# The order of the prologue of a fused attention and FFN kernel: weight blocks, low halves and statistics

## What was changed

The first weight block is loaded ahead of the tokens' tiles, which follow in pairs after blocks 0 and 1. All 16 low halves of the weight blocks go to VectorE; GpSimd does none. The order on VectorE is set so that statistics and bias sums stand between the low halves; the bias sums of blocks 4 to 7 come after the last low half, alternating with the first low halves of NW. Within a block of the seven tiles, the order is by product (high by high for all tiles, then high by low, then low by high), and each product waits only for the half it reads. The three `row` matmuls of chunk 3 move from behind blocks 1 to 3 into tile 7, and the bias column sums from ahead of tile 7 to ahead of tile 10. The statistics of chunk 2 (`bn` 4 to 7, `stats` 1, `dg` 2) leave the prologue for the timetable of the FFN; chunk 2's rows move behind the second projection group of chunk 3 and chunk 1's rows behind the second of chunk 2. The last four of the eight weight staging buffers and some token buffers have other addresses.

```diff
@@ -53,18 +53,16 @@
 
 GROUPS = []
 for _J in (3, 2, 1, 0):
-    if _J == 3:
-        GROUPS += [("R", 2, _r) for _r in range(3)]
     GROUPS.append(("C", _J, 0))
     for _i in range(ND):
         GROUPS.append(("B", _J, _i))
+        if _J >= 2 and _i == 1:
+            GROUPS += [("R", _J - 1, _r) for _r in range(3)]
     for _c in range(_J, 4):
         for _jj in range(4):
             GROUPS.append(("S", 4 * _J + _jj, _c))
         if (_J, _c) == (1, 1):
             GROUPS += [("R", 0, _r) for _r in range(3)]
-    if _J == 3:
-        GROUPS += [("R", 1, _r) for _r in range(3)]
 _vg = [("V", _j, _h) for _j in range(16) for _h in range(2)]
 GROUPS += _vg[:2] + [("X", 0, 0)] + _vg[2:] + [("Z", 0, 0)]
 for _c in range(4):
@@ -143,7 +141,7 @@
 PROD = {}
 for _p in range(8, 32):
     _q, _r = divmod(_p, 8)
-    PROD[_p] = (0, 4 + 20 * _r, gend("R", 1, 2) + 4 + 25 * _r, gend("R", 0, 2) + 4 + 14 * _r)[_q]
+    PROD[_p] = (0, gend("R", 2, 2) + 3 + 16 * _r, gend("R", 1, 2) + 4 + 21 * _r, gend("R", 0, 2) + 4 + 14 * _r)[_q]
 
 EXP0 = (gend("X", 0, 0) + 12) // 16 * 16 + 8.5
 WV0 = gend("B", 0, 7) + 6
@@ -221,8 +219,9 @@
     for q, (kind, a, b) in enumerate(GROUPS):
         t = GEND[q] + 2
         if kind == "R":
-            if b == 0 and a < 2:
-                extra.append((max(GEND[q - 1] - 7, PROD[15] + 10 if a == 1 else 513), "dg", a))
+            if b == 0:
+                due = (513, PROD[15] + 10, 0)[a]
+                extra.append((max(GEND[q - 1] - 7, due), "dg", a))
         elif kind == "B":
             extra.append((t + 2, "blo", (a, b)))
         elif kind == "S":
@@ -231,9 +230,10 @@
             extra.append((t, "vadd", (a, b)))
         elif kind == "O":
             extra.append((t - 1, "oev", a * ND + b))
-    for u in range(8, 16):
-        sp.append((4 + 8 * (u - 8), "xnat", u))
-        extra.append((20 + 8 * (u - 8), "bn", u))
+    for u in range(4, 16):
+        t = 0.1 if u < 8 else 50 + 8 * (u - 8)
+        sp.append((t, "xnat", u))
+        extra.append((t + (0 if u < 8 else 14), "bn", u))
     for kt in range(ND):
         t = WV0 + 20 * kt
         sp.append((max(WV0, t - 30), "wvld", kt))
@@ -290,12 +290,13 @@
                 sp.append((ld + 0.2, "hfld", u))
                 pool.append((ld + 8, "ht", u))
                 sp.append((at["oev", u] + 1.5, "ost", u))
-    for i, name in enumerate(("stA", "sqrt", "stB", "sqrt", "stC")):
-        t = at["bn", 15] + 4 + 4 * i
-        if name == "sqrt":
-            act.append((t, "sqrt", 4 + i // 2))
-        else:
-            dve.append((t, name, 2))
+    for r, u in ((1, 7), (2, 15)):
+        for i, name in enumerate(("stA", "sqrt", "stB", "sqrt", "stC")):
+            t = at["bn", u] + 0.5 + r * i
+            if name == "sqrt":
+                act.append((t + 0.3, "sqrt", 2 * r + i // 2))
+            else:
+                dve.append((t, name, r))
     sp.append((gend("S", 3, 3) + 7, "bvld", 0))
     for m in range(40):
         t = exp_at(m)
@@ -390,12 +391,12 @@
     W_AT = [R_AT[0], R_AT[1], R_AT[2], BB_AT]
     WQT = [sb(f"WQT{i}", W_AT[i], [128, ND, D], BF16) for i in range(2)]
     WKT = [sb(f"WKT{i}", W_AT[2 + i], [128, ND, D], BF16) for i in range(2)]
-    WST = [sb(f"WST{i}", (R_AT[4] if i < 4 else MW_AT) + 4096 * i, [128, D], F32) for i in range(8)]
+    W_ST = [R_AT[4] + 4096 * i for i in range(4)] + [H_AT + 8192, H_AT + 12288, YP_AT, Y_AT]
+    WST = [sb(f"WST{i}", W_ST[i], [128, D], F32) for i in range(8)]
     QST = [[sb(f"QST{a}{i}", R_AT[4] + 8192 * a + 4096 * i, [128, D], I32) for i in range(2)]
            for a in range(2)]
 
-    XN_AT = ([MW_AT + 4096 * i for i in range(4)] + [YP_AT, Y_AT] * 2
-             + [R_AT[1] + 4096 * i for i in range(4)] * 2)
+    XN_AT = [MW_AT + 4096 * i for i in range(4)] + [R_AT[1] + 4096 * i for i in range(4)] * 3
     XNAT = [sb(f"XNAT{i}", XN_AT[i], [128, D], F32) for i in range(16)]
     ACQ = [sb(f"ACQ{i}", H_AT + 4096 * i, [128, D], F32) for i in range(2)]
 
@@ -500,14 +501,14 @@
     a_c, a_b, a_s, a_neg = sem("a_c"), sem("a_b"), sem("a_s"), sem("a_neg")
     a_ex, a_ph, a_wv, a_v = sem("a_ex"), sem("a_ph"), sem("a_wv"), sem("a_v")
 
-    v_set, v_wq, v_ac, v_bn, v_st = sem("v_set"), sem("v_wq"), sem("v_ac"), sem("v_bn"), sem("v_st")
+    v_set, v_wl, v_ac, v_bn, v_st = sem("v_set"), sem("v_wl"), sem("v_ac"), sem("v_bn"), sem("v_st")
     v_n, v_xu, v_xn = sem("v_n"), sem("v_xu"), sem("v_xn")
     v_col, v_dg = sem("v_col"), sem("v_dg")
     v_f1, v_f2, v_b, v_mx, v_gm = sem("v_f1"), sem("v_f2"), sem("v_b"), sem("v_mx"), sem("v_gm")
     v_wv, v_v, v_zs, v_rz, v_o, v_oz = (sem("v_wv"), sem("v_v"), sem("v_zs"), sem("v_rz"),
                                         sem("v_o"), sem("v_oz"))
 
-    g_wk, g_wq, g_hl, g_hs, g_xl = sem("g_wk"), sem("g_wq"), sem("g_hl"), sem("g_hs"), sem("g_xl")
+    g_hl, g_hs, g_xl = sem("g_hl"), sem("g_hs"), sem("g_xl")
     g_yl, g_acc, g_hx = sem("g_yl"), sem("g_acc"), sem("g_hx")
     g_mask, g_gm, g_v, g_pl, g_ht, g_oz = (sem("g_mask"), sem("g_gm"), sem("g_v"), sem("g_pl"),
                                            sem("g_ht"), sem("g_oz"))
@@ -552,21 +553,21 @@
     def prog_pe(tensor):
         w = Waits(tensor)
 
+        def n_mm(t, ec, a, b):
+
+            kt, hf = divmod(t, 2)
+            w.wait_ge(a_wq, ec + 1)
+            w.wait_ge(a_wk, ec + 1)
+            w.wait_ge(v_wl, 2 * ec + b + 2 * a)
+            return tensor.matmul(PB[MBANK[t]][:], WKT[a][:, ec, kt * 128:kt * 128 + 128],
+                                 WQT[b][:, ec, hf * CW:hf * CW + CW],
+                                 start=(ec == 0 and (a, b) == (0, 0)),
+                                 stop=(ec == ND - 1 and (a, b) == (1, 0)))
+
         def n_tile(t, ecs):
-            kt, hf = divmod(t, 2)
             for ec in ecs:
-                w.wait_ge(a_wq, ec + 1)
-                w.wait_ge(a_wk, ec + 1)
-                if ec % 2 == 0:
-                    w.wait_ge(v_wq, ec // 2 + 1)
-                else:
-                    w.wait_ge(g_wq, ec // 2 + 1)
-                w.wait_ge(g_wk, ec + 1)
                 for a, b in PAIRS:
-                    i = tensor.matmul(PB[MBANK[t]][:], WKT[a][:, ec, kt * 128:kt * 128 + 128],
-                                      WQT[b][:, ec, hf * CW:hf * CW + CW],
-                                      start=(ec == 0 and (a, b) == (0, 0)),
-                                      stop=(ec == ND - 1 and (a, b) == (1, 0)))
+                    i = n_mm(t, ec, a, b)
             return i
 
         def row(c, r, ps):
@@ -576,25 +577,32 @@
             return tensor.matmul(ps[:], ONES[:], ROWS[c][:, r, :], start=True, stop=True)
 
         for ec in range(ND):
-            for t in range(7):
-                i = n_tile(t, [ec])
-                if ec == ND - 1:
-                    i.then_inc(p_n, 1)
-            if 1 <= ec < 4:
-                w.wait_ge(a_row, ec - 1)
-                row(3, ec - 1, PB[7]).then_inc(p_row, 1)
-
-        w.wait_ge(v_ac, 2 * ND)
-        w.wait_ge(a_row, 3)
-        for b in range(2):
-            for i8 in range(ND):
-                i = tensor.matmul(PB[7][:, b * 8 + i8:b * 8 + i8 + 1], ACQ[b][:, i8 * 128:i8 * 128 + 128],
-                                  ONES[:, 0:1], start=True, stop=True)
-        i.then_inc(p_rc, 1)
-        for t in range(7, 16):
+            for a, b in PAIRS:
+                for t in range(7):
+                    i = n_mm(t, ec, a, b)
+                    if ec == ND - 1 and (a, b) == (1, 0):
+                        i.then_inc(p_n, 1)
+        w.wait_ge(v_n, MFREE[7])
+        for r, ecs in enumerate((range(0, 3), range(3, 6), range(6, ND))):
+            i = n_tile(7, ecs)
+            if r == 2:
+                i.then_inc(p_n, 1)
+            w.wait_ge(a_row, r)
+            row(3, r, PB[7]).then_inc(p_row, 1)
+        for t in range(8, 16):
+            w.wait_ge(v_n, MFREE[t])
+            if t == 10:
+
+                w.wait_ge(v_ac, 2 * ND)
+                w.wait_ge(a_row, 3)
+                for b in range(2):
+                    for i8 in range(ND):
+                        i = tensor.matmul(PB[7][:, b * 8 + i8:b * 8 + i8 + 1],
+                                          ACQ[b][:, i8 * 128:i8 * 128 + 128], ONES[:, 0:1],
+                                          start=True, stop=True)
+                i.then_inc(p_rc, 1)
             if t == 15:
                 w.wait_ge(a_rc, 1)
-            w.wait_ge(v_n, MFREE[t])
             n_tile(t, range(ND)).then_inc(p_n, 1)
 
         def ffn_free(n):
@@ -817,7 +824,6 @@
         def f1(n):
             kind, ci, k, g = tile_of(n)
             K = ci * NF + k
-            w.wait_ge(v_bn, 16)
             w.wait_ge(a_sf, K - 1)
             w.wait_ge(p_f, n + 1)
             scalar.activation(YP[K % 2][:], PB[ffn_bank(n)][:], AF.Identity, scale=S1[:, k * 8:k * 8 + 1],
@@ -906,16 +912,17 @@
             w.wait_ge(v_v, v + 1)
             scalar.activation(VT[j][:, 0, h * CW:h * CW + CW], VF[v % 2][:], AF.Copy).then_inc(a_v, 1)
 
```

(98 more changed lines are left out.)

## The program it belongs to

```python
B, T, D, F, G = 8, 2048, 1024, 4096, 128
xn = (x - mean(x)) / sqrt(var(x) + 1e-5)                 # per row
# attention: one softmax over the whole lower triangle of each batch element
q, k, v = xn @ Wq + bq, xn @ Wk + bk, xn @ Wv + bv
s = where(causal, (q @ k.T) / 32, -1e30)
e = exp(s - s.max(axis=(-2, -1)))
attn = (e / e.sum(axis=(-2, -1))) @ v
# FFN with its own layer norm and int weights, scaled by groups of 128
h = (xn - mean(xn)) / sqrt(var(xn) + 1e-5) * gamma + beta
y = silu(h @ dequant(fc1_q, fc1_scales) + fc1_bias)
z = y @ dequant(fc2_q, fc2_scales) + fc2_bias
out = x + attn + xn + 0.5 * z
```

## Where the time went without the edit

| | us |
|---|---|
| median of 3 runs | 1778.74 |
| lowest run | 1777.91 |
| the profiled execution's own time | 1781.32 |
| span of its slowest core (core 3) | 1779.8 |
| spans of its 8 cores | 1762.4 to 1779.8 |
| TensorE busy (matmul), core 3 | 1692.5 (95%) |
| VectorE busy | 1295.9 (73%) |
| ScalarE busy | 906.9 (51%) |
| GpSimd busy | 1086.6 (61%) |

### Its profile

The page is one execution under the profiler, slowest core; times in us unless marked ns, Lnnn a source line. Parts: engine busy times, 40 slices in busy tenths (PEclk is TensorE's granted clock), DMA queues, the critical chain, the costliest instruction groups (busy, mean ns, idle before and its releaser), DMA issues.

```text
span 1779.8 us, 31846 instructions; the slowest of 8 cores (1762.4 to 1779.8 us)
## 1 busy us (share of the span) xinstructions
PE 1692.5 (95%) x8028; PEld 783.9 (44%) x8028; DVE 1295.9 (73%) x1809; ACT 906.9 (51%) x1399; POOL 1086.6 (61%) x885
## 2 busy tenths in 40 slices
PE   3898989999999999999999999999996799999998
PEld 1443434444445444444444444444443344444443
DVE  6778988887667897778766776766774676676665
ACT  1345766666554554444543788885442233333333
POOL 2553667677445685555554677776665576666666
PEclk9899999999999999999999999999998899999999
DMA  7517655555434341132225333343127464333222
GB/s 211 165 60 224 196 159 166 164 172 177 143 113 162 120 137 60 36 109 92 83 72 163 101 122 116 116 134 101 36 82 221 154 201 157 100 109 107 76 92 101
DMA packets 115277, 227.42 MB, mean 128 GB/s; under 512 B 14496, under 2 KB 21664, under 8 KB 115104
## 3 DMA queue, kind: packets, MB, share of 16 engines
q1 hardware_dynamic: 115104, 225.40, 40.0%
HBM read 161.39 MB, written 63.96 MB: 127 GB/s over the span
## 4 chain that ended last, share of the span: by engine, by line
PE 90%; DMA 3%; DVE 2%; issue 1%; SPq 1%; ACT 1%; POOL 1%; DVEq 0%; POOLq 0%; ACTq 0%
PE PB L639 12%; PE PB L641 12%; PE PB L630 12%; PE PB L631 12%; PE PB L736 10%; PE PB L717 9%; PE PB L699 9%; PE PB L686 9%; PE PB L566 5%; DMA Q<-hq 1%; DMA XT<-xT 1%; DMA XNAT<-x 1%; SPq L1443 1%; PE PB L576 0%; DVE YP L1109 0%
## 5 line engine op out<-in xcount | busy, mean ns | idle before, releaser
L1308 POOL TENSOR_TENSOR ACC<-ACC,TMP 128x512 f32<-128x512 f32 x496 | 636.6, 1285 | 465.1 <-ACT TMP L843 464.6
L1109 DVE SCALAR_TENSOR_TENSOR YP<-PB,CST,YP 128x512 f32<-128x512 f32 x896 | 670.1, 748 | 215.8 <-PE PB L631 176.0
L843 ACT ACTIVATE TMP<-PB,CST 128x512 f32<-128x512 f32 x496 | 340.0, 686 | 665.9 <-PE PB L641 655.2
L1126 DVE SCALAR_TENSOR_TENSOR ACC<-PB,CST,ACC 128x512 f32<-128x512 f32 x496 | 370.6, 747 | 191.3 <-PE PB L641 172.9
L639 PE MATMUL PB<-Y,Q 128*128 128x512 bf16 x1024 | 390.6, 381 | 22.4 <-DMA Q<-hq 19.3
L630 PE MATMUL PB<-H,Q 128*128 128x512 bf16 x1024 | 389.2, 380 | 17.3 <-DMA Q<-hq 8.0
L641 PE MATMUL PB<-Y,Q 128*128 128x512 bf16 x1024 | 390.3, 381 | 3.4 <-POOL Y L1298 3.4
L631 PE MATMUL PB<-H,Q 128*128 128x512 bf16 x1024 | 389.3, 380 | 0.0
L736 PE MATMUL PB<-PP,VT 128*128 128x512 bf16 (+2 forms) x960 | 266.6, 351 | 0.0
L699 PE MATMUL PB<-XC,BT 128*128 128x512 bf16 (+3 forms) x960 | 260.5, 347 | 0.0
L717 PE MATMUL PB<-WV,XC 128*128 128x512 bf16 x768 | 248.3, 380 | 0.0
(11 more groups left out here) (95 smaller groups left out, 1317.2 us busy)
## 6 DMA issues: line engine op xcount, KB each, us to landing
Q<-hq SPq DMA_DIRECT2D x192, 256.0 KB, 2.9
QST<-q SPq DMA_DIRECT2D x64, 512.0 KB, 5.9
hq<-Q SPq DMA_DIRECT2D x64, 256.0 KB, 2.7
XNAT<-x SPq DMA_DIRECT2D x16, 512.0 KB, 7.6
WST<-wqk SPq DMA_DIRECT2D x16, 512.0 KB, 9.5
XT<-xT SPq DMA_DIRECT2D x32, 256.0 KB, 6.3
hX<-XN SPq DMA_DIRECT2D x32, 256.0 KB, 2.6
HRR<-xT SPq DMA_DIRECT2D x32, 256.0 KB, 3.9
```

Of the source, the lines that this page charges most:

```text
L843: scalar.activation(TMP[u % 4][:], PB[ffn_bank(n)][:], AF.Identity, scale=sc).then_inc(a_f2, 1)
L1109: vector.scalar_tensor_tensor(YP[K % 2][:], PB[ffn_bank(n)][:], S1[:, k * 8 + g:k * 8 + g + 1], YP[K % 2][:], ALU.mult, ALU.add).then_inc( ...
L1126: vector.scalar_tensor_tensor(ACC[:, g, :], PB[ffn_bank(n)][:], sc, ACC[:, g, :], ALU.mult, ALU.add).then_inc(v_f2, 1)
L1308: gpsimd.tensor_tensor(ACC[:, g, :], ACC[:, g, :], TMP[u % 4][:], ALU.add).then_inc(g_acc, 1)
```

## Forecast, written ahead of the run

The prediction took TensorE, starting late, to set the end of the first 150 us, with VectorE pacing the first seven tiles. It summed 1778.7 - 19 + 5 to about 1765 us, between 1752 and 1777.

## On the chip

The edit hardly moved the run time (+0.42%).

The changed kernel takes 1786.33 us (median of 5 runs, 1783.42 to 1788.54); the kernel before, in the same comparison, 1779.78 us. The ratio is 1.0042, 95% interval 1.0024 to 1.0061: slower by 6.6 us, where 1765 us were forecast.

What follows compares the result with a forecast made beforehand.

Steps and rivals of the forecast that it cites:

- the gain of 19 us at the start: In the prologue: the product ends near 115 us instead of 133.9 us, taking 19 us off the kernel's time.
- the 5 us given back: In the first FFN tiles: chunk 2's statistics, about 14 us of VectorE, cause an estimated 5 us of TensorE stalls.
- a start at 11 us: In the prologue: the first block lands by about 9 us, so TensorE starts at about 11 us, not 30.56.
- seven tiles by 60: In the prologue: VectorE paces the first seven tiles with some 45 us of work; they end near 60 us.
- the product by 115 us: At the prologue's end: tiles 7 to 15 take 49 us, row and column sums about 5, ending near 115 us.
- the loads of the token tiles: In the first FFN tiles: four token tiles load only after the product, so VectorE waits; 5 us of TensorE stalls overall.
- The 7.63 us: In the kernel before: VectorE was said to wait 7.63 us on a load, taken as a model for the FFN.
- the low half's price: In the prologue: a low half on VectorE takes 3.14 us beside GpSimd and 1.22 us without it.
- VectorE falling behind in the FFN: Behind the product: chunk 2's row matmuls and projections stop TensorE over 20 us, some 1785 us; no separate chance given.

Runs made afterwards that it cites:

- the kernel with the longest one (15 us): The changed kernel with chunk 2's statistics back in the prologue and the FFN timetable as before; ratio 0.9948 to the kernel before, lowest time 1776.26 us.

## Afterwards

### Why the prediction was wrong

**The main cause.** The change is slower (ratio 1.0042, interval 1.0024 to 1.0061) because it moves VectorE work into the first 180 us or so of the FFN, to places where TensorE then has to wait for VectorE. Chunk 2's statistics go from the prologue into the first FFN tiles, and those of chunks 1 and 0 are pushed back onto the busy end of chunk 2's normalisation. The stretch from the first to the 98th f1 (the evictions of FFN tiles on VectorE; medians of the eight cores) then takes 190.1 us instead of 176.6, and that 13.5 us outweighs the 7.4 us by which the FFN starts earlier. With this half of the change alone on the old prologue the stretch takes 190.9 us and the span grows by 15.5. With it undone and the new prologue kept, the stretch takes 178.2 us, and the 98th f1 comes at 311.0 us, against 310.9 in the kernel before. With the statistics of chunks 2, 1 and 0 all but taken out and everything else left, it took 177.4 us, at a lower clock at which the changed kernel's FFN took 193.7.

Two steps of the prediction failed: the gain of 19 us at the start, of which the FFN saw 7.4, and the 5 us given back, which became 13.5. Together they turn a forecast of 14 us faster into some 6 us slower.

**The product ends when forecast, but the FFN doesn't start then.** The forecast was a start at 11 us, seven tiles by 60 and the product by 115 us, 19 us earlier; core 5 shows 10.5, 58.0 and 113.5, and the low half at 1.23 us without GpSimd beside it. The step that failed took TensorE's end for the FFN's start. The FFN also needs the last low half of NW, and in VectorE's list the later low halves alternate with chunk 3's normalisation, 5.09 us a round. Its third operation, for the bias column, waits for the bias column sums, and those stayed where they were (from 78.0 us before, from 78.1 after), since the change sets them ahead of tile 10 instead of tile 7. So the product ended 14.7 us earlier (median of cores; the forecast had counted from core 3's 133.9 us, the latest of eight, whose median is 130.3) and the first f1 came 7.4 us earlier. With the column sums one tile sooner (from 70.7 us) and ScalarE's evictions reordered the first f1 came another 6.3 us earlier, at 120.2 us.

**What was given back was mis-sized.** The prediction allowed 5 us for about 14 us of VectorE work (chunk 2's statistics) in the FFN's first tiles, where VectorE was busy 45.97 of 50 us, and expected VectorE to wait there for the loads of the token tiles. The 5 us was not worked out. For the first 14 f1 it came out, by luck: they lost 5.0 us (20.6 instead of 15.6). But in the stretch to the 98th f1 VectorE waited for no load at all; TensorE waited for evictions that stood behind the statistics. (The 7.63 us that the prediction took for such a wait in the kernel before was the load's own time on core 3; VectorE had idled 2.23 us.) What counts there is order: VectorE runs its list in sequence, and a triple of `bn` (1.6 us) or a chain of nine small operations (2.4 us) stands whole between two evictions, while TensorE has five FFN banks and fills one about every 0.8 us. The other 8.5 us the prediction left out, with the second move in the diff: chunk 1's and 0's statistics shift 44 slots back (a slot is one FFN tile of the plan), and chunk 2's normalisation comes later and denser. From the 56th to the 70th f1, where TensorE had been busy throughout, VectorE's work grows from 21.2 us in 23.8 to 34.6 us in 34.5. That stretch alone loses 10.4 us, while the one ahead of it gains 3.7 and the one behind it, up to the 98th, loses 1.9.

**What the low half's price meant.** The Trainium skill, page "SBUF — State Buffer", section "SBUF: two separate sides", says that VectorE and GpSimd share a pair of ports as an exclusive lock, and that a VectorE operation with two SBUF inputs contends for it with a GpSimd operation that reads SBUF. The traces agree: the subtraction of two SBUF tiles took 3.14 us beside GpSimd and 1.23 without, while the low half of NW, with one input in PSUM, kept 0.68 us when GpSimd was 82% busy (90 to 120 us of the changed kernel). The prediction used that price for the weights' low halves, where it held, and not for chunk 3's normalisation, whose subtraction of two SBUF tiles (L1087) took 1.04 us beside GpSimd and 0.68 without.

**The other side.** The prediction named VectorE falling behind in the FFN as its strongest way to be wrong, at 1785 us, close to the 1786.33 measured, and then gave it no room in a range that ended at 1777. It thought a loss of over 20 us was needed for that; 13.5 was enough, since more than half of the gain was lost before the FFN began.

**What stays open.** The pieces do not add up: 3.0 us without chunk 2's bn_stats, 3.2 without those of chunks 1 and 0, about 13 with the chains of small operations gone as well, and that last kernel left VectorE less to do in the stretch (busy 142.4 us) than the kernel before (155.6). The share of the small chains alone, and of the later and denser normalisation of chunk 2, was not measured by itself. About 3 of the 13.5 us can be the clock, which was at its lower level for 5.4 us longer in that stretch (12.2 us against 6.8), at half speed. The idle end of the product is not what brings that: the kernel with the longest one (15 us) had the lower clock there for 7.3 us and lost only 1.6 us in the stretch.

### What to carry to other kernels

When work moves off a startup phase, look at the engine that carries it in the phase where it lands, stretch by stretch: if that engine's operations there already fill the time, moved work costs its length and sometimes more, because it stands whole between evictions (here 7.2 us more of VectorE work made a stretch 13.5 us longer). Before counting an early end as a gain, list everything the next phase waits for, and check that each of those chains starts earlier too. A change with two halves is best run as the two halves: here one alone had no gain that the runs show, and the other alone cost 15 us.

### What the hardware showed beside that

Small VectorE operations are not always small. An operation on 128x8 elements took 0.16 to 0.20 us in most places, but in the FFN single ones took up to 1.2. These rows are from the timelines of VectorE and of GpSimd on core 5 of the changed kernel:

```profile
259.68 1.20 DVE L1006 TENSOR_TENSOR NA<-MR 128x8 f32<-128x8 f32 x1
260.98 0.17 DVE L1007 TENSOR_TENSOR NA<-NA,VE 128x8 f32<-128x8 f32 x1
261.25 0.17 DVE L1008 TENSOR_SCALAR NA<-NA 128x8 f32<-128x8 f32 x1
```

```profile
259.59 1.26 POOL L1320 TENSOR_TENSOR ACC<-ACC,TMP 128x512 f32<-128x512 f32 x1 [0.47 <-ACT TMP L849]
```

The long one ends at 260.88 us, and the GpSimd operation that had started just ahead of it at 260.85. Others do the same: on the eight cores of the changed kernel 31 operations on 128x8 elements took over 0.3 us, and each of them ended within 0.1 us of the end of a GpSimd operation; in the kernel before 56 did, all of them too. Copies and operations with one input tile are among them. Why they wait is not shown.

A chain of nine such operations took 2.4 us for 128x4 at the start of the FFN, while GpSimd was nearly idle (1.16 us of 26), and 3.6 us for 128x8 a little ahead of these rows (252.28 to 255.92 us).
